# Query and key parts staged through DRAM once, with values and routing logits in the same pass

## What was changed

Queries are written to DRAM as three parts instead of six copies, and loaded in three pieces for each half of the stack; the key weights are tripled, so that the key parts lie on 96 partitions and are stored without a broadcast. Each chunk has its own buffer for parts. Values and routing logits of two chunks come from one product each in the first stage, not from steps of the loop. The constant rows go through SyncE's queue. The zeros and the token table wait until all chunks are loaded, as does SyncE before the loop's transfers; the shared weights are loaded at the seventh turned maximum.

```diff
-    early = [("v", c) for c in range(NCH)] + [("route", 0), ("probs", 0), ("routeT", 0)]
+    early = [("routeT", 0), ("probs", 0)]
...
-        q_d = scratch("q_d", (NCH, PRODUCTS, D, QC), BF16)
+        q_d = scratch("q_d", (NCH, 3, D, QC), BF16)
...
-        q_part = part(2048, 1536).bitcast(BF16).rearrange("p (i a t) -> p i a t", i=2, a=3)
+        q_part = part(2048, NCH * 768).bitcast(BF16).rearrange("p (i a t) -> p i a t", i=NCH, a=3)
...
+        PAIR_W = KD + E0
+        STACK_LOADS = 16 * 2 * 4
...
+            sp.wait_ge(const_rows_ready, 1)
+            sp.dma_start(rows_d.rearrange("n (a b) -> a n b", a=TT), const_rows).then_inc(const_rows_out, 16)
...
+            sp.wait_ge(const_rows_out, 16)
+            for half in range(2):
+                sp.dma_start(k_stack[HALF * half:HALF * half + BIAS_ROWS, :, :],
+                             rows_d.unsqueeze(1).broadcast_to([BIAS_ROWS, KVH, T])).then_inc(const_in, 16)
 
             for c in range(NCH):
                 sp.wait_ge(parts_ready, c + 1)
+                sp.dma_start(q_d[c].rearrange("a x t -> x a t"), q_part[:, c, :, :]).then_inc(parts_out[c], 16)
                 first = 0
                 for n in (3, 2, 1):
-                    ps = slice(first, first + n)
-                    sp.dma_start(q_d[c, ps].rearrange("p x t -> x p t"), q_part[:, c % 2, 0:n, :]
-                                 ).then_inc(parts_out[c], 16)
-                    sp.dma_start(k_d[c, ps].rearrange("p x t -> x p t"),
-                                 k_part[:, c % 2, 3 - n, :].unsqueeze(1).broadcast_to([KD, n, QC])
+                    sp.dma_start(k_d[c, first:first + n].rearrange("p x t -> (p x) t"), k_part[0:KD * n, c, 3 - n, :]
                                  ).then_inc(parts_out[c], 16)
                     first += n
-                sp.wait_ge(parts_out[c], 96)
+                sp.wait_ge(parts_out[c], 64)
                 for half in range(2):
-                    rows = slice(HALF * half + BIAS_ROWS, HALF * half + KROWS)
-                    sp.dma_start(q_stack[rows, c, :, :].rearrange("r s t -> r (s t)"),
-                                 q_d[c].rearrange("p (d u s) t -> (p d) u (s t)", d=DH, u=2)[:, half, :]
-                                 ).then_inc(stack_in[c], 16)
-                    sp.dma_start(k_stack[rows, :, QC * c:QC * (c + 1)],
+                    at = HALF * half + BIAS_ROWS
+                    sp.dma_start(k_stack[at:at + PRODUCTS * DH, :, QC * c:QC * (c + 1)],
                                  k_d[c].rearrange("p (d g) t -> (p d) g t", g=KVH)).then_inc(stack_in[c], 16)
-            sp.dma_start(ws1, ws1_d).then_inc(shared_in, 16)
-            sp.dma_start(ws2, ws2_d.rearrange("(a p) d -> p a d", p=P)).then_inc(shared_in, 16)
+                    for n in (3, 2, 1):
+                        sp.dma_start(q_stack[at:at + DH * n, c, :, :].rearrange("r s t -> r (s t)"),
+                                     q_d[c, 0:n].rearrange("a (u d s) t -> u a d (s t)", u=2, d=DH)[half]
+                                     ).then_inc(stack_in[c], 16)
+                        at += DH * n
+            for c in range(NCH):
+                sp.wait_ge(stack_in[c], STACK_LOADS)
...
+            for c in range(NCH):
+                pool.wait_ge(stack_in[c], STACK_LOADS)
             pool.dma_start(sums_d.rearrange("(a p) w -> p a w", p=P),
                            zeros[:, :].unsqueeze(1).broadcast_to([P, TT, ACCW])).then_inc(sums_zero, 16)
...
             def take_qk(c):
 
                 if c >= 2:
-                    act.wait_ge(parts_out[c - 2], 96)
+                    act.wait_ge(parts_ready, c - 1)
...
+            def values_and_logits(i):
+
+                ts = slice(2 * TPC * i, 2 * TPC * (i + 1))
+                both = bank[6][:, 0:2 * TPC * PAIR_W].rearrange("p (a w) -> p a w", w=PAIR_W)
+                dve.wait_ge(v_aug_cleared, 1)
+                dve.wait_ge(rrms_ready, 1)
+                dve.wait_ge(values_logits_ps, i + 1)
+                dve.tensor_tensor(v_aug[:, ts, :, 0:DH], both[:, :, 0:KD].rearrange("p a (g d) -> p a g d", g=KVH),
+                                  bv_rows[:, :, :].unsqueeze(1).broadcast_to([P, 2 * TPC, KVH, DH]), ALU.add)
+                dve.tensor_tensor(logits[:, ts, :], both[:, :, KD:PAIR_W], over_tiles(rrms[:, ts], E0), ALU.mult
+                                  ).then_inc(values_logits_read, 1)
...
+            normalise_chunk(2)
+            parts(1)
+            values_and_logits(0)
+            normalise_chunk(3)
+            parts(2)
+            parts(3)
+            values_and_logits(1)
...
-                pe.matmul(bank[4 + c % 2][0:KD, :], Wkp[:, :], xnT[:, ts], start=True, stop=True).then_inc(k_ps, 1)
-            pe.wait_ge(weights_in, 16)
+                pe.matmul(bank[4 + c % 2][0:3 * KD, :], Wkp[:, :], xnT[:, ts], start=True, stop=True).then_inc(k_ps, 1)
+                if c % 2 == 1:
+                    pe.wait_ge(rwT_ready, 1)
+                    if c > 1:
+                        pe.wait_ge(values_logits_read, c // 2)
+                    for a in range(2 * TPC):
+                        t = TPC * (c - 1) + a
+                        mm = pe.matmul(bank[6][:, PAIR_W * a:PAIR_W * (a + 1)], xnT[:, P * t:P * (t + 1)], Wv_rwT,
+                                       start=True, stop=True)
+                    mm.then_inc(values_logits_ps, 1)
```

More of the change, by code:

```diff
@@ L54 @@
 STREAM, TOPK_EVERY, EXP_FIRST, VALUES_LATE, SIDE_LATE = 1 / 2200, 4, 1.0, 0.8, 1.0
-SIDE_WORK = {"v": ("vector", 1.2, 0.3), "route": ("vector", 2.6, 0.4), "routeT": ("scalar", 0.9, 0.6),
-             "turn_max": ("vector", 0.22, 1.15), "turn_out": ("vector", 0.9, 0.6), "token_of": ("vector", 0.4, 0.2),
+SIDE_WORK = {"routeT": ("scalar", 0.9, 0.6), "turn_max": ("vector", 0.22, 1.15), "turn_out": ("vector", 0.9, 0.6), "token_of": ("vector", 0.4, 0.2),
              "take": ("scalar", 0.25, 0.28), "hidden": ("vector", 1.1, 0.69), "y": ("vector", 1.5, 0.5),
@@ L62 @@
 MAX_BANKS = (0, 1, 7)
-SIDE = ("v", "route", "turn_max", "turn_out", "routeT", "token_of", "take", "hidden", "y", "attnT", "s0", "xn1")
+SIDE = ("turn_max", "turn_out", "routeT", "token_of", "take", "hidden", "y", "attnT", "s0", "xn1")
 def columns(*sizes):
@@ L72, in columns @@
     return out, at
-FIRST_COLS, FIRST_W = columns(("slope", 1), ("chunk_start", 1), ("bq", 1), ("bk", 1), ("Wq", D), ("Wk", KVH * DH))
+FIRST_COLS, FIRST_W = columns(("slope", 1), ("chunk_start", 1), ("bq", 1), ("bk", 1), ("Wq", D), ("Wk", 3 * KVH * DH))
 REST_COLS, REST_W = columns(
-    ("rwT", E0), ("nw_col", 1), ("hid_bias", (E0 + E1 + 1) * FT), ("Wv", KVH * DH), ("Wo", D), ("bv_rows", KVH * DH),
+    ("Wv", KVH * DH), ("rwT", E0), ("nw_col", 1), ("hid_bias", (E0 + E1 + 1) * FT), ("Wo", D), ("bv_rows", KVH * DH),
     ("bo_rows", D), ("nw_rows", D), ("rb_rows", E0), ("gw", E1), ("gb_rows", E1), ("decay", 1), ("first", 1),
@@ L189, in run @@
                 self.rows_in[n] = self.sync + 2.2
-            elif kind == "route":
-                self.logits = self.on_vector(0, 1.8)
             elif kind == "token_of":
@@ L355, in two_layers @@
         slopes, chunk_start = (first_w[0:NCH * H, FIRST_COLS[name]] for name in ("slope", "chunk_start"))
-        bk = first_w[0:KVH * DH, FIRST_COLS["bk"]]
-        rw_raw, nw_col, hid_bias, Wv, Wo, bo_rows, nw_rows, rb_rows, gw, gb_rows, decay, first = (
-            rest_w[:, REST_COLS[name]] for name in ("rwT", "nw_col", "hid_bias", "Wv", "Wo", "bo_rows", "nw_rows",
+        bk = first_w[0:3 * KVH * DH, FIRST_COLS["bk"]]
+        rwT, nw_col, hid_bias, Wo, bo_rows, nw_rows, rb_rows, gw, gb_rows, decay, first = (
+            rest_w[:, REST_COLS[name]] for name in ("rwT", "nw_col", "hid_bias", "Wo", "bo_rows", "nw_rows",
                                                     "rb_rows", "gw", "gb_rows", "decay", "first"))
@@ L363, in two_layers @@
         bqs = sb("bqs", [D, 1])
-        rwT = sb("rwT", [D, E0])
+        Wv_rwT = rest_w[:, REST_COLS["Wv"].start:REST_COLS["rwT"].stop]
         ident = sb("ident", [P, P])
@@ L424, in two_layers @@
         q_f, q_rest = part(0, 2, QC), part(1024, 2, QC)
-        q_part = part(2048, 1536).bitcast(BF16).rearrange("p (i a t) -> p i a t", i=2, a=3)
+        q_part = part(2048, NCH * 768).bitcast(BF16).rearrange("p (i a t) -> p i a t", i=NCH, a=3)
         KD = KVH * DH
-        k_f, k_rest = part(3584, 2, QC)[0:KD], part(4608, 2, QC)[0:KD]
-        k_part = part(5632, 1536)[0:KD].bitcast(BF16).rearrange("p (i a t) -> p i a t", i=2, a=3)
+        k_f, k_rest = part(5120, 2, QC)[0:3 * KD], part(6144, 2, QC)[0:3 * KD]
+        k_part = part(7168, NCH * 768)[0:3 * KD].bitcast(BF16).rearrange("p (i a t) -> p i a t", i=NCH, a=3)
         NB = NCH * H
-        bias_rows = part(7168, 3072)[0:NB].bitcast(BF16).rearrange("p (r t) -> p r t", r=BIAS_ROWS)
-        positions_f, pos_f, pos_rest = (part(10240 + QC * i, QC)[0:NB] for i in range(3))
```

(110 more changed lines are left out.)

## What the kernel has to compute

```python
# layer 0: causal attention, 16 query heads on 4 key/value heads of width 8, position bias
scores = jnp.einsum('bhgqd,bhkd->bhgqk', qg, k) * scale
bias = jnp.where(causal, slopes.reshape(KVH, G, 1, 1) * rel, -jnp.inf)
attn = jax.nn.softmax(scores + bias[None], axis=-1)
out = jnp.einsum('bhgqk,bhkd->bhgqd', attn, v)      # then out @ Wo + bo
# layer 0: each of 16 experts takes its 128 best tokens
logits = (xf / rms * norm_weight) @ router_weight.T + router_bias
_, idx = jax.lax.top_k(logits.T, top_k)
h = jax.nn.gelu(jnp.einsum('ecd,efd->ecf', xe, fc1_weight) + fc1_bias[:, None, :], approximate=False)
# layer 1: RWKV recurrence over time, and 8 experts with top 2 and a shared one
```

## The kernel as it stood

| what | value |
|---|---|
| time, median of 3 | 855.21 us (855.12 to 860.21) |
| profiled execution | 856.12 us, span 854.3 us |
| granted TensorE clock, mean | 0.835 |
| TensorE (PE) busy | 705.5 us, 83% |
| VectorE (DVE) busy | 638.5 us, 75% |
| ScalarE (ACT) busy | 450.4 us, 53% |
| GpSimd (POOL) busy | 197.2 us, 23% |
| DMA moved | 47.98 MB |

### One profiled run, no edit

The page is one execution under the profiler, slowest core; times in us unless marked ns, Lnnn a source line. Parts: engine busy times, 40 slices in busy tenths (PEclk is TensorE's granted clock), DMA queues, the critical chain, the costliest instruction groups (busy, mean ns, idle before and its releaser), DMA issues.

```text
span 854.3 us, 14654 instructions
## 1 busy us (share of the span) xinstructions
PE 705.5 (83%) x5097; PEld 359.5 (42%) x5097; DVE 638.5 (75%) x1395; ACT 450.4 (53%) x922; POOL 197.2 (23%) x195
## 2 busy tenths in 40 slices
PE   4428788797987999979899899999886899899980
PEld 1116323231232234423444344445333456799880
DVE  7534899899898998997777878577643496888724
ACT  4110324360763877725175377687875356287751
POOL 7900000000000000007231040311101057367670
PEclk9655768695896999977699699799978799599996
DMA  6998310100101010000132031211202301144435
GB/s 154 154 215 161 80 45 1 45 1 11 33 7 53 2 54 3 3 1 2 40 79 60 25 77 39 58 45 33 57 2 99 99 31 49 57 60 69 61 32 151
DMA packets 58810, 47.98 MB, mean 56 GB/s; under 512 B 5745, under 2 KB 52465, under 8 KB 58257
## 3 DMA queue, kind: packets, MB, share of 16 engines
q1 hardware_dynamic: 47986, 37.31, 17.8%
q0 software_dynamic: 10752, 9.73, 7.7%
HBM read 27.89 MB, written 18.94 MB: 55 GB/s over the span
## 4 chain that ended last, share of the span: by engine, by line
PE 50%; DVE 22%; DMA 10%; ACT 6%; issue 6%; POOL 4%; SPq 2%; ACTq 0%; POOLq 0%; DVEq 0%
PE bank L1614 15%; PE bank L1599 12%; DVE part_max L1152 8%; PE bank L1580 5%; DMA acc_d<-arena,add_to 5%; ACT arena L961 3%; DMA k_d<-arena 3%; PE bank L1541 2%; PE bank L1531 2%; PE bank L1603 2%; POOL in_segment L856 2%; PE bank L1584 2%; PE bank L1713 1%; POOL acc_d L893 1%; PE bank L1565 1%
## 5 line engine op out<-in xcount | busy, mean ns | idle before, releaser
L961 ACT ACTIVATE arena<-bank 128x512 f32<-128x512 f32 (+3 forms) x640 | 295.7, 538 | 213.0 <-PE bank L1599 161.8
L1152 DVE TENSOR_REDUCE part_max<-bank 128x1 f32<-128x512 f32 (+3 forms) x640 | 353.6, 604 | 62.8 <-PE bank L1580 35.5
L1580 PE MATMUL bank<-k_stack,q_stack 60*128 60x512 bf16 (+3 forms) x640 | 201.3, 408 | 57.7 <-DVE part_max L1152 37.0
L1599 PE MATMUL bank<-q_stack,k_stack 60*128 60x512 bf16 (+3 forms) x640 | 170.2, 377 | 15.4 <-ACT arena L961 9.9
L1614 PE MATMUL bank<-arena,v_aug 128*32 128x512 f32 (+3 forms) x1280 | 157.1, 564 | 0.6
L1599 PEld LDWEIGHTS bank<-q_stack,k_stack 60*128 60x128 bf16 x640 | 44.9, 95 | 170.6 <-ACT arena L961 149.1
L1580 PEld LDWEIGHTS bank<-k_stack,q_stack 60*128 60x128 bf16 x640 | 53.4, 97 | 121.1 <-DVE part_max L1152 91.3
L856 POOL DMA_INDIRECT in_segment<-cand_at_d,row_of x16 | 15.3, 954 | 306.2 <-DVE segment_of L1244 301.7
L1584 PE MATMUL bank<-hide_q,ident_b 64*128 64x128 bf16 x512 | 70.9, 242 | 0.0
L893 POOL DMA_INDIRECT acc_d<-arena,add_to x39 | 60.7, 1556 | 36.8 <-ACT arena L1041 29.3
L873 POOL DMA_INDIRECT sums_d<-arena,token_of x16 | 25.5, 1592 | 149.4 <-DVE arena L1259 133.4
(11 more groups left out here) (262 smaller groups left out, 827.7 us busy)
## 6 DMA issues: line engine op xcount, KB each, us to landing
arena<-in_fc_dram SPq DMA_DIRECT2D x32, 256.0 KB, 2.8
q_stack<-q_d SPq DMA_DIRECT2D x8, 384.0 KB, 7.5
rows_d<-arena SPq DMA_DIRECT2D x3, 890.5 KB, 6.8
lay1b<-rows_d SPq DMA_DIRECT2D x13, 205.5 KB, 2.8
acc_d<-zeros SPq DMA_DIRECT2D x2, 1088.0 KB, 5.3
q_stack<-in_w_dram SPq DMA_DIRECT2D x1, 2048.0 KB, 9.2
arena<-acc_d SPq DMA_DIRECT2D x8, 256.0 KB, 4.9
q_d<-arena SPq DMA_DIRECT2D x4, 384.0 KB, 8.2
```

The source lines that it names most:

```text
L961: act.activation(probsT[:, n % NP, lo:QC], bank[2 + n % 3][:, lo:QC], ACT.Exp).then_inc(probsT_ready, 1)
L1152: dve.reduce_max(part_max[:, k % 3, j % 2 * (G // 2) + j // 2, a, kc:kc + 1], bank[MAX_BANKS[n % 3]][:, 0:w], AX.X).then_inc(max_read, 1)
L1580: mm = pe.matmul(bank[MAX_BANKS[n % 3]][:, 0:w], q_stack[rows, c, slot, P * a:P * (a + 1)], k_stack[rows, g, QC * kc:QC * kc + w], start=T ...
L1599: mm = pe.matmul(bank[2 + n % 3][:, lo:QC], k_stack[rows, g, P * kt:P * (kt + 1)], q_stack[rows, c, slot, lo:QC], start=True, stop=True)
```

## Timing with the edit

Change in run time: +4.1%.

The changed kernel takes 890.66 us (887.61 to 893.91) against 855.16 us (853.59 to 860.21) measured beside it: a ratio of 1.0411, 95% interval 1.0371 to 1.0452. The forecast was 841 us and faster.

What follows compares the result with a forecast made beforehand. The prediction took the way to the first attention product, not an engine, as the bound. Four 11 us chunk cycles, expert loads and maxima put the first exponential product near 79 us, 14 earlier: 855.2 - 14 is 841 us, range 828 to 851.

Steps and rivals of the forecast that it cites:

- the cycle of one chunk's stores and loads on SyncE: Before the loop: four stores and eight loads a chunk, estimated at 11 us, against 12.5 us before.
- the loop carries the start to the end one to one: The loop after the first exponential product, bound by VectorE and TensorE, keeps the whole 14 us gain to the end.
- the way to the other side: Zeros, table and expert loads delay the maxima by 12 us, the reordered loop loses a few more: 858 us; no separate chance.
- The gain: First exponential product near 79 us instead of 93.2, 14 us earlier, taken in full off the kernel's 855.2 us.
- The four cycles of 11 us in the sum: SyncE before the loop: from the first store near 21 us, four chunks are issued by about 65 us.
- SyncE's wait for all stacks: Before the expert loads: SyncE waits from about 65 us, all chunks issued, until they land by 70.
- The maxima: Before the first exponential product: six stores of maxima take 4.2 us to issue, landing behind the expert loads about 3.
- Values and logits left the loop: First stage: values and logits are computed there, ending with its other compute near 40 us.
- ScalarE's waits for stores: First stage: with a buffer per chunk, ScalarE no longer waits for stores.
- the 40 forecast: First stage: its compute should end near 40 us.
- GpSimd's zeros and table left the stretch: Before the loop: zeros, table and shared weights, about 2.5 MB, leave this stretch of DMA traffic.

## Review

### Why the prediction was wrong

**The main cause: the query loads were shaped so that few DMA engines carry them.** The forecast counted bytes, 1,728 instead of 2,112 KB for a chunk, and put the cycle of one chunk's stores and loads on SyncE at 11 us, from the 12.5 us measured before, some 6 of them waiting for the stores. This term is the step that failed: it has nothing in it for how many DMA engines the new loads use. The new loads have 3, 2 and 1 blocks of 8 rows as their outermost count, and the DMA share in the waits fell to 0.11 to 0.12, about two of 16 engines, at 47 to 49 GB/s. A chunk's four stores report to SyncE by 64 semaphore increments, 16 each; for the third chunk the last eight came 7 us and more after the first 52. The wait became 10.2 to 10.5 us and the cycle 17.2 us.

With the rows as the outermost count (24, 16 and 8), same bytes and same number of transfers, the cycle was 12.8 us, the first product for the exponentials came at 97.3 instead of 114.3 us, and the kernel took 877.28 instead of 890.66 us (1.0225 instead of 1.0411 times the kernel before). The query stores and loads of the change, put alone into the kernel before, took it from 857.62 to 883.25 us, with its first product for the exponentials 25.2 us later. This is the larger part of the loss. Shares and increments show how many engines were late; which ones they are, no view here tells.

The Trainium skill has a rule for this, in "DMA: Bandwidth & Descriptors", section "Why a DMA increments its semaphore by 16 and not by 1": a transfer runs on the largest number of engines, up to 16, that divides the slowest dimension (leaving out those of size 1) of both its sides, and here on the lowest-numbered ones. By that rule the three loads of a half would use 3, 2 and 8 engines, and the lowest two would carry 272 KB each of a chunk's 768, the third 144 (an estimate from that page). By that rule, the trace agrees: about 1.9 busy engines at the end of the waits, and increments of 13 engines early, one later and two last. It agrees with the spread rows too, which would use 12, 16 and 8 engines: the last chunk's loads, eight transfers, come with 58 packets under 512 B in the changed kernel (85.3 to 100.8 us) and 104 with the rows spread (72.6 to 83.9 us), which is what one packet for each engine of each transfer comes to, 2 x (16 + 3 + 2 + 8) and 2 x (16 + 12 + 16 + 8).

**The second cause: the new order of the loop.** The forecast assumed that the loop carries the start to the end one to one, and named a reordered loop only as the way to the other side. With the order of before put back into the changed kernel, the time fell from 890.66 to 880.57 us (ratio 1.0263 instead of 1.0411) at the same late start. With the rows spread as well, the old order was worth 14.3 us (877.28 to 863.0). So of the 35.5 us lost, 21.1 lie before the first product for the exponentials, 17.0 of them by the shape of the loads, and 10 to 14 in the order. The forecast had named this loss as a few us.

How the new order loses is only partly seen. With the rows spread, it reaches the gather of the candidates earlier (375.2 against 390.4 us) and yet ends the exponentials later (the last starts at 676.0 against 666.5 us). From 500 to 600 us, new order and then old (busy time of PE, PEld, DVE, ACT and POOL, granted clock, DMA share, GB/s):

```profile
500.00:600.00 100.00, 96.71 (x693) 43.62 (x693) 65.11 (x131) 69.72 (x132) 20.61 (x16) 0.88 0.23 49
```

```profile
500.00:600.00 100.00, 96.62 (x785) 44.16 (x785) 70.69 (x143) 71.77 (x140) 19.03 (x15) 0.92 0.22 47
```

TensorE is equally busy, at a granted clock of 0.88 instead of 0.92, and 693 matmul records stand against 785. Whether the clock is cause or companion was not tried, so why this order loses stays open.

**That the loop carries its start to the end was right for a late start.** In the kernels with the old order, a later first product for the exponentials comes back in the time nearly one to one. The one earlier start, by 4.3 us, gave 1.6 us (0.5 to 4.3), so that a gain is carried in full, as the forecast had it, is not shown:

| kernel | first product for the exponentials, against 93.2 us | time, against the kernel before beside it |
|---|---|---|
| before, with the query pieces | +25.2 us | +25.6 us |
| changed, old order | +20.9 us | +23.0 us |
| changed, old order, rows spread | +4.3 us | +5.4 us |
| the same, SyncE not waiting for the stacks | -4.3 us | -1.6 us |

**The gain was over-estimated too.** Even with the rows spread and the old order, the kernel took 863.0 us, 5.4 more than the one before. Three terms fell short. First, the wait for the first chunk's stores: issued by 22.7 us, they let the loads go at 33.3 us in the changed kernel, as in the kernel before; storing 384 KB less did not shorten it. The four cycles of 11 us in the sum had no room for this first one, 17.4 us from store to store even with the rows spread. Second, the cycle was 12.8 us with the rows spread, where 11 was expected. Third, SyncE's wait for all stacks ahead of the expert loads and the maxima: without it the first product for the exponentials came at 88.9 instead of 97.5 us and the time was 855.95 us, 0.3% under the kernel before. The forecast had this wait in its sum with 5 us; it took 10.9 us in the changed kernel (89.91 to 100.8 us) and 7.6 with rows spread and the old order. The maxima took 6.2 us to land in the changed kernel, beside zeros and expert loads released with them, where 3 was expected and 2.8 was measured before; what held them up was not tried by itself. So the whole change, in its best shape tried, was worth no more than 4.3 us of earlier start and some 2 us of time.

**What was right.** Values and logits left the loop for 5.5 us of TensorE in the first stage (3.65 and 1.88), ScalarE's waits for stores (26.0 us before) went away, the parts of the last chunk were ready at 38.7 us, near the 40 forecast, and GpSimd's zeros and table left the stretch. None of that set the first exponential, which SyncE's chain did.

### What to carry to other kernels

Count a transfer by its outermost dimension as well as by its bytes: a load whose outermost count is 3 or 2 may run on that few DMA engines, and a DMA share near 2/16 while a queue waits is how the profile shows it. A store queued behind such a load waits for its last engine, so a chain of store and load pays it once a chunk. When steps leave a loop whose order is computed, keep the old order for the rest as one candidate: here that alone was worth 10 to 14 us.

### What was not expected of the hardware

- Issuing a load with the outermost counts 3, 2 and 1 took SyncE 1.9 us for three; with 24, 16 and 8 it took 1.3 us.
- In the last wait of the changed kernel, from 96 to 100 us, 26 of 30 packets were of 8 KB or more and 53 GB/s moved at a DMA share of 0.127: 53 / (0.127 x 16) = 26 GB/s for a busy engine. Before, from 60 to 70 us, 1,438 of 1,501 packets were under 2 KB, and it was 185 / (0.84 x 16) = 14 GB/s.
- In the changed kernel TensorE's granted clock was 0.50, the lower of its two levels (1.2 GHz), from 38 to 120 us. The engine was idle from 80 to 100 us and busy throughout from 116 to 120; from 125 to 130 the mean was 0.97.
